# Second graph layer: counts searched for large values while the last outputs travel, first tile's products right behind its transposes

## The edit

The eight `Abs` passes move from the loop over tiles (two in each of the turns 0 to 3) to ScalarE's stream right behind the store of the last output, with a `Sqrt` on one value ahead of them. VectorE reduces the in-degrees and the row of maxima before its loop; TensorE transposes that row before its loop, and VectorE reads the result in turn 1 and not in turn 6. TensorE runs `features(0)` right behind `transposes(0)`; the later ones stay where they were. The row and its maxima move to another small buffer.

```diff
-        parts_f = rt[:, 0, 0, :]
-        any_left, any_row = rt[:, 1, 0, :], rt[:, 2, 0, 0:1]
+        parts_f = cmp8[:, 2, :]
+        any_left, any_row = cmp8[:, 0, :], cmp8[:, 1, 0:1]
...
             # VectorE
+                dve.wait_ge(indeg_ps, 1)
+                own(nc.vector.tensor_reduce(wdeg[:, :], PS[:, 5, 0:2 * NT].rearrange("p (i m) -> p i m", m=2), AX, ALU.add))
+                own(nc.vector.reciprocal(wdeg[:, :], wdeg[:, :]))
+                own(nc.vector.tensor_scalar(wdeg[:, :], wdeg[:, :], 1.0 / B_UP, None, ALU.mult))
+                dve.wait_ge(cb_ready, NT)
+                nc.vector.tensor_reduce(any_row, any_left, AX, ALU.max).then_inc(cb_seen, 1)
+
                 for i in range(NT + 3):
...
-                    if i == 4:
-                        dve.wait_ge(indeg_ps, 1)
-                        ...
-                        dve.wait_ge(cb_ready, NT)
-                        nc.vector.tensor_reduce(any_row, any_left, AX, ALU.max).then_inc(cb_seen, 1)
-                    if i == 6:
+                    if i == 1:
                         dve.wait_ge(cb_ps, 1)
                         own(nc.vector.tensor_reduce(parts_f[0:1, 0:1], PS[0:1, 5, P:2 * P], AX, ALU.max))
                         nc.vector.tensor_scalar(parts[0:1, :], parts_f[0:1, 0:1], 0.0, 1.0, ALU.is_gt, ALU.add).then_inc(parts_ready, 1)
...
             # TensorE
+                pe.wait_ge(cb_seen, 1)
+                nc.tensor.transpose(PS[0:1, 5, P:2 * P], any_row, ident[:, :]).then_inc(cb_ps, 1)
                 pe.wait_ge(lo_done, split_before + 2 * DK)
+
                 for i in range(NT):
                     if i >= 2:
                         pe.wait_ge(mid.xnt_sb, i - 1)
                     transposes(i, mid, XN, i % 2)
-                    if i >= 1:
+                    if i == 0:
+                        features(0)
+                    if i >= 2:
                         features(i - 1)
-                    if i == 6:
-
-                        pe.wait_ge(cb_seen, 1)
-                        nc.tensor.transpose(PS[0:1, 5, P:2 * P], any_row, ident[:, :]).then_inc(cb_ps, 1)
                 features(NT - 1)
...
             # ScalarE
                 total = act.value_load(rtab[0:1, 2 * E:2 * E + 1], min_val=E, max_val=SLOTS0 - 2)
+
+                nc.scalar.activation(sm[:, 7, 0:1], eps_t[:, 0:1], ACT.Sqrt)
+                act.wait_ge(counts_in, 16)
+                for t in range(NT):
+                    if t > 0:
+                        act.wait_ge(cb_ready, t)
+                    nc.scalar.activation(abs_out, CAB[:, NT + t, :], ACT.Abs, accum_out=any_left[:, t:t + 1]).then_inc(cb_ready, 1)
                 act.wait_ge(y_stored, total * 16 + 16)
                 act.sem_inc(all_stored, 1)
...
-                act.wait_ge(counts_in, 16)
                 for i in range(NT):
                     deviation(i, mid)
...
                     if i >= 1:
                         high_of_beta(i - 1)
-                    if i < 4:
-                        for t in (2 * i, 2 * i + 1):
-                            if t > 0:
-                                act.wait_ge(cb_ready, t)
-                            nc.scalar.activation(abs_out, CAB[:, NT + t, :], ACT.Abs, accum_out=any_left[:, t:t + 1]).then_inc(cb_ready, 1)
```

More of the change, by code:

```diff
@@ L1036, in _ @@
                         low_of_token(i)
-                    if i == 4:
-                        dve.wait_ge(indeg_ps, 1)
-                        own(nc.vector.tensor_reduce(wdeg[:, :], PS[:, 5, 0:2 * NT].rearrange("p (i m) -> p i m", m=2), AX, ALU.add))
-                        own(nc.vector.reciprocal(wdeg[:, :], wdeg[:, :]))
-                        own(nc.vector.tensor_scalar(wdeg[:, :], wdeg[:, :], 1.0 / B_UP, None, ALU.mult))
-                        dve.wait_ge(cb_ready, NT)
-                        nc.vector.tensor_reduce(any_row, any_left, AX, ALU.max).then_inc(cb_seen, 1)
-                    if i == 6:
+                    if i == 1:
                         dve.wait_ge(cb_ps, 1)
```

## What the kernel has to compute

```python
edge_index = jnp.stack([src, dst])                       # 16384 edges
x = x + gnn0(layernorm(x), edge_index, ...)              # dense graph layer
x = x + ffn0(layernorm(x), ...)                          # 8 experts, top 2
# _L1_gnn_ref, on x = layernorm(x):
alpha = x @ wc
beta = x @ wn
sums = jax.ops.segment_sum(beta[dst], src, num_segments=x.shape[0])
counts = jax.ops.segment_sum(jnp.ones_like(src, dtype=beta.dtype), src, num_segments=x.shape[0])
gamma = sums / counts[:, None]
x = x + (alpha + gamma + bias)
x = x + ffn1(layernorm(x), ...)                          # 8 experts, top 2
```

## Baseline

| what | value |
|---|---|
| time, median of 3 runs | 1159.63 us (1159.19 to 1160.69) |
| time of the profiled execution | 1157.99 us |
| its span | 1156.3 us, mean granted TensorE clock 0.937 |
| TensorE matmuls busy over the whole span | 996.8 us (86%) |
| VectorE / ScalarE busy over the whole span | 644.4 us (56%) / 392.6 us (34%) |
| ScalarE issues the last store of expert outputs | at 885.59 us |
| GpSimd's first gather | at 890.38 us |
| first tile: its transposes start / its products start | at 900.38 / 907.36 us |
| first 12 products of the first tile | 4.97 us; the next 12: 2.75 us |
| transpose of the row of maxima (L1364) | at 948.73 us |
| last features end and neighbour products start | at 965.53 us |
| stretch 890 to 910 us | TensorE busy 4.63 of 20.00 us, granted clock 0.50 |
| stretch 931 to 952 us | TensorE busy 17.33 of 21.00 us, granted clock 1.00 |

### Profiler output for the unedited kernel

The page is one execution under the profiler, slowest core; times in us unless marked ns, Lnnn a source line. Parts: engine busy times, 40 slices in busy tenths (PEclk is TensorE's granted clock), DMA queues, the critical chain, the costliest instruction groups (busy, mean ns, idle before and its releaser), DMA issues. The chain is left out here.

```text
span 1156.3 us, 29939 instructions
## 1 busy us (share of the span) xinstructions
PE 996.8 (86%) x11865; PEld 773.0 (67%) x11881; DVE 644.4 (56%) x1287; ACT 392.6 (34%) x639; POOL 90.9 (8%) x135
## 2 busy tenths in 40 slices
PE   4699895888799999989999999999996579719990
PEld 2244444877799999978999999999995234504440
DVE  6998777998882475788222222248223565612334
ACT  1243334657661263666111111146112421201110
POOL 2000010020000000000000000000001300030003
PEclk9899996899999999999999999999998799859996
DMA  8330153599982165598200000043521380432225
GB/s 280 145 135 37 37 213 110 183 346 347 357 315 89 50 235 213 187 360 312 84 18 18 18 9 18 18 149 107 206 82 48 116 274 1 132 116 71 91 91 181
DMA packets 67681, 167.69 MB, mean 145 GB/s; under 512 B 5825, under 2 KB 18561, under 8 KB 67521
## 3 DMA queue, kind: packets, MB, share of 16 engines
q1 hardware_dynamic: 58688, 142.10, 34.0%
q0 software_dynamic: 6080, 19.93, 5.5%
q10 hardware_dynamic: 2880, 5.24, 1.2%
HBM read 143.40 MB, written 25.95 MB: 146 GB/s over the span
## 5 line engine op out<-in xcount | busy, mean ns | idle before, releaser
L1256 PE MATMUL PS<-R,U 128*128 128x128 f16 x9600 | 551.2, 221 | 23.5 <-DVE R L822 19.9
L1256 PEld LDWEIGHTS PS<-R,U 128*128 128x128 f16 x9600 | 546.9, 99 | 30.0 <-DVE R L822 20.9
L448 DVE SCALAR_TENSOR_TENSOR U<-U 128x1024 f16<-128x1024 f32 x192 | 222.2, 1218 | 48.3 <-ACT U L444 46.8
L444 ACT ACTIVATE U<-U 128x1024 f16<-128x1024 f32 x192 | 186.6, 1050 | 76.2 <-issue 68.2
L1256 PE MATMUL PS<-U,R 128*128 128x512 f16 x480 | 107.0, 379 | 0.0
L1534 ACT ACTIVATE R<-PS,R 128x128 f32<-128x128 f32 x160 | 44.5, 369 | 131.3 <-PE PS L1256 131.3
L822 DVE SCALAR_TENSOR_TENSOR R<-PS,R 128x512 f16<-128x512 f32 x20 | 13.8, 688 | 133.7 <-ACT R L1512 133.7
L1164 PE MATMUL PS<-U,R 128*128 x298 | 74.3, 401 | 15.5 <-DVE U L782 13.1
L1256 PEld LDWEIGHTS PS<-U,R 128*128 128x128 f16 x480 | 46.0, 98 | 52.2 <-DVE R L843 0.5
L782 DVE TENSOR_SCALAR U<-R 128x1024 f16 x156 | 74.5, 478 | 0.2
L1164 PEld LDWEIGHTS PS<-U,R 128*128 x312 | 31.8, 102 | 57.7 <-issue 27.0
(11 more groups left out here) (301 smaller groups left out, 788.1 us busy)
## 6 DMA issues: line engine op xcount, KB each, us to landing
U<-in_L_ffn_wv_dram SPq DMA_DIRECT2D x32, 1024.0 KB, 7.2
U<-in_L_ffn_w_dram SPq DMA_DIRECT2D x30, 1024.0 KB, 5.4
U<-in_L_ffn_wg_dram SPq DMA_DIRECT2D x28, 1024.0 KB, 7.0
U<-in_L_ffn_W_dram SPq DMA_DIRECT2D x24, 512.0 KB, 8.6
slots_y<-R ACTq DMA_DIRECT2D x20, 256.0 KB, 2.6
slots_x<-R SPq DMA_DIRECT2D x1, 4352.0 KB, 15.2
edge_counts<-R SPq DMA_DIRECT2D x16, 256.0 KB, 2.0
U<-in_L_ffn_wg_dram SPq DMA_DIRECT2D x2, 2048.0 KB, 14.9
```

Of the source, the lines that this page charges most:

```text
L444: nc.scalar.activation(half(block, 0, range(PIECE)), piece, ACT.Copy, scale=W_UP).then_inc(hi_done, 1)
L448: nc.vector.scalar_tensor_tensor(half(block, 1, range(PIECE)), piece, W_UP, half(block, 0, range(PIECE)), ALU.mult, ALU.subtract).then_inc ...
L1256: last = nc.tensor.matmul(out, left(a), right(b), start=(start and n == 0 and a + b == 0), stop=(stop and n == len(pairs) - 1 and a == 1))
```

## Measured

New time over old: 0.9953, so close to no change.

The changed kernel takes 1154.47 us (median of 7 runs, 1151.94 to 1156.34) against 1159.63 us before (median of 7, 1158.12 to 1161.28): ratio 0.9953, 95% interval 0.9941 to 0.9965. (A ratio given with an interval can differ by 0.0002 to 0.0004 from the quotient of the two medians beside it.)

What follows compares the result with a forecast made beforehand. A loop through VectorE, ScalarE and TensorE was taken to bound the stage. Some 8 us won, less about 0.5 us and 1.5 to 2.5 us at the start, net 5.5 of 1159.63 us: 1154.1 us, range 1151.3 to 1157.4.

Steps and rivals of the forecast that it cites:

- the wait for the row: Turn 6, ahead of tile 7: VectorE no longer waits for the transposed row of maxima, 4.4 us won with slower transposes.
- the passes: Turns 2 to 4 without passes: about 1.5 us back for each of tiles 3 and 4, 0.7 for tile 5.
- the small operations: VectorE's two small operations on the row of maxima, now in turn 1: about 0.5 us lost.
- the early features(0): Ahead of tile 1's transposes: tile 2 ready about 2.5 us later, TensorE idle some 5 us; part returns.
- the start as a whole: Stage start: 3 us lost to the last pass, 1.3 us won back; with early features(0), 1.5 to 2.5 us lost.
- The case against the gain: ScalarE late at the passes, TensorE at half clock through features(1): start loses 8 us and more, 1161 us; slower: chance 0.04.

## Afterwards

### Why the prediction was right, and where its terms missed

The prediction said 1154.1 us, within 1151.3 to 1157.4; 1154.47 us was measured, ratio 0.9953 (0.9941 to 0.9965). The main cause of the measured gain is that VectorE no longer waits, in the turn of tile 6, for a tiny transpose that stood behind a whole features block in TensorE's stream. VectorE waited 3.97 us for it and TensorE then 4.26 us for VectorE. With that transpose alone moved in the kernel before, it took 1153.16 us beside 1158.79 us for the kernel before on the same chip (0.9948, 0.9930 to 0.9966), as much as the whole change; with it alone put back in the changed kernel, 1158.27 us (0.9999, 0.9986 to 1.0012). The change's other two parts nearly cancel: in the stage from the last store to the neighbour products, the passes and reductions taken out of the loop are worth 5.0 us, and the early features(0) costs 4.0 us.

That the forecast came within 0.4 us is in part luck. Its terms leave 4.4 us for the wait for the row, about 1.5 us for the passes (3.7 us in the loop, less 1.7 us at the start and 0.5 us for the small operations), and at most 0.8 us lost by the early features(0), as the start as a whole was put at 1.5 to 2.5 us. The stage measured 5.3, 5.0 and -4.0 us: two terms were too small by 4.4 us together, and one loss was too small by over 3 us.

Point by point:

- *VectorE's wait for the row of maxima goes, 4.4 us "with the slower transposes that follow it".* The mechanism held, the size was short. Tile 7's transposes came 5.75 us behind tile 6's and not 10.18, 4.43 us less. That is from start to start and so does not hold the slower transposes of tile 7 themselves, and TensorE's 4.26 us of idle time ahead of it also left the products behind it slow: twelve took 3.79 us, now 2.75, and with the four transposes ahead of them the neighbour products come 1.45 us sooner still (-4.86 us at tile 7, -6.31 us at their start). The whole term was 5.88 us. The row showing 3.79 us stood in the timeline of the kernel before and was not added.
- *1.5 us for each of tiles 3 and 4, 0.7 us for tile 5, as Abs passes no longer hold up the square root.* Tiles 4 and 5 held (1.53 and 0.72 us). Tile 3 did not: it came 8.00 us behind tile 2, not 7.25 us less 1.5. This step failed because ScalarE's passes no longer set that distance: TensorE did, with features(1) in slow products (4.70 us for twelve) ahead of tile 3's transposes. With features(0) put back behind the transposes of tile 1 in the changed kernel, the two tiles are 5.96 us apart (922.26 - 916.30), 1.3 us less than before and near what the step had. There tile 2 gains too: it comes 7.95 us behind tile 1 and not 9.91, 1.96 us that the forecast did not count.
- *About 0.5 us lost to VectorE's two small operations on the row of maxima, now in turn 1.* They hold it for 0.37 us there. As the same two leave turn 6, where they cost 0.36 us, they are not a loss on the whole.
- *The start, 3 us lost as VectorE waits for the last of the eight passes, 1.3 us won back from the table load.* Counted from the store, the first outputs were taken up 2.38 us later, and the first transposes came 1.03 us later. Passes and table load took what the rows of before said: table load 1.28 us, passes 1.18 us from start to start.
- *features(0) early makes tile 2 ready about 2.5 us late, TensorE idle for some 5 us ahead of it.* The wait was there, 5.43 us. Tile 2 came 1.07 us later than before, nearly all of it there already at tile 0 (1.03 us), since in the kernel before tile 2 too was held up: its square root in ScalarE's stream (L1605) stood behind the copy of the first tile's product (L1609) and two passes (rows below). Beside the same kernel with features(0) put back in its old place, the early products cost 4.0 us of the stage, and the kernel takes 1152.85 us with them and 1148.71 without, on one chip. The prediction compared with the kernel before only, where the passes' gain hides most of this loss.
- *The case against the gain* had ScalarE reach the passes late and TensorE run at half clock through features(1), for 8 us and more lost at the start and 1161 us. ScalarE was not late: its table load began at 886.25 us and its last pass ended at 897.05, where the prediction had about 887 and 898 us. The half clock came for a part: the first twelve of features(1)'s 24 products ran at a granted clock of 0.50 (917 to 921 us) and took 1.95 us longer, the next twelve took 2.75 us.

The rows of the kernel before, on what held up tile 2:

```profile
912.37 0.60 ACT L1609 ACTIVATE U<-PS 128x512 f16<-128x512 f32 x1 [4.17 <-PE PS L1341]
...
914.04 1.06 ACT L1624 ACTIVATE R<-U 128x1024 f16<-128x1024 f16 x1
...
915.09 0.28 ACT L1605 ACTIVATE sm<-mv,eps_t 128x1 f32<-128x1 f32 x1
915.47 0.16 DVE L1007 RECIPROCAL rstd<-sm 128x1 f32<-128x1 f32 x1 [4.16 <-ACT sm L1605]
...
916.36 0.63 PE L1335 MATMUL PS<-ident,R 128*128 128x128 f32 x4 [1.44 <-DVE R L1008]
```

Two stretches of the changed kernel, with the busy time of each engine and the granted clock (PEclk):

```profile
core 0: us, PE busy (x) PEld busy (x) DVE busy (x) ACT busy (x) POOL busy (x), PEclk, DMA share, GB/s
912.00:917.00 5.00, 0.00 (x0) 0.00 (x0) 4.13 (x10) 1.02 (x3) 1.02 (x1) 0.80 0.00 0
917.00:921.00 4.00, 3.96 (x12) 1.97 (x13) 2.63 (x5) 0.60 (x1) 0.95 (x2) 0.50 0.45 131
```

TensorE does nothing from 912 to 917 us, and the granted clock falls within that time; the products that follow are at 0.50, which is the lower of the engine's levels, 1.2 GHz of 2.4. The Trainium skill ("TensorE: Matmul & The Clock Gate", section "Why this matters for your kernels") names idle gaps between bursts of products as what takes the clock back down. The trace agrees: behind this gap of 5.43 us the clock is 0.50.

The table load took 1.28 us in both kernels, behind the first statistics before the change and ahead of the passes with it. The Trainium skill ("ScalarE activation tables: per-element evaluation and per-set limits", section "What a function is on this engine") puts functions of two different sets one table load of 1283 ns apart; the trace agrees.

The stage ends 6.31 us sooner, while the time fell by 5.2 us by the medians. The 1 us between them is within what executions of one kernel differ by (1151.94 to 1156.34 us), and where it goes is not shown. From the start of the neighbour products to the end the changed kernel takes 191.5 us in both its profiles and the kernel before 190.8 us; the three kernels with one part moved lie between 189.4 and 190.9 us.

### What to carry to other kernels

Where one engine answers another in a fixed order, look at what stands ahead of the answer in the stream of the one that gives it: a 0.27 us transpose behind 5 us of products cost the waiting engine 4 us and the stage 5.3 to 6.2. A wait that leaves TensorE idle has a second price, the slow products behind it, and it is read from their duration beside the same group at full clock. Ask of an early start of one tile what it pushes back: here it was the next tile's transposes, and with them the chain of the tile after. Take the parts of a change apart before keeping it, as this one was 4 us better without its last part.

### What the runs showed of the hardware

The slow phase behind idle time is not of one length. Twelve products of 512 columns, 2.75 us at full clock, took 3.79 and 4.37 us behind 4.26 us of idle time in two kernels, 4.95 us behind 5.08 us, 4.70 and 4.80 us behind 5.43 us in two profiles of one kernel, and 4.62 to 5.25 us at the start of the stage. Behind 1.44 us of idle time they took 2.75 us.

The four transposes ahead of the products are slow as well, 0.73 to 1.09 us and not 0.63. From their start to the start of the second twelve products it is 3.05 us at full clock, 4.50 and 4.74 us behind the gaps of 4.26 us, and 5.41 to 5.67 us behind those of 5.08 and 5.43 us. So in these five cases a gap of 4.26 us cost about 1.5 and 1.7 us on top of itself, and one of 5.08 or 5.43 us cost 2.4 to 2.6 us. These are single executions, and they do not show what sets the difference.
